# One-core attention and mixture-of-experts block: expert weights loaded into their own places and split there, and a last stage shared by VectorE and ScalarE

**Profiler page.** One profiled execution on the slowest core, in us unless ns is written; L12 is line 12 of the kernel. 1 busy time (PEld: TensorE's weight loads), 2 busy tenths in 40 slices (PEclk: granted clock), 3 DMA queues, 4 the chain that ended last, 5 costly groups with the idle time before them and its releaser, 6 DMA issues.

```text
span 689.6 us, 12671 instructions
## 1 busy us (share of the span) xinstructions
PE 552.6 (80%) x4116; PEld 419.9 (61%) x4116; DVE 463.2 (67%) x1134; ACT 366.2 (53%) x681; POOL 329.9 (48%) x342
## 2 busy tenths in 40 slices
PE   0567899898889889879889999868888999999300
PEld 0345564564556455443667888757777999999300
DVE  2786974788748983775497675516777666665288
ACT  1254489357762869038654533526667666666200
POOL 3456155025421444015253777752655677777521
PEclk9977999899998999799999999998999999999755
DMA  8996000000000000000210543645999788786692
GB/s 295 307 299 225 1 3 2 1 3 1 3 2 0 3 1 2 1 2 3 75 53 17 210 145 106 211 170 143 217 215 226 120 141 134 135 137 105 101 349 91
DMA packets 54702, 73.36 MB, mean 106 GB/s; under 512 B 4784, under 2 KB 48496, under 8 KB 54640
## 3 DMA queue, kind: packets, MB, share of 16 engines
q1 hardware_dynamic: 40192, 53.25, 25.3%
q0 software_dynamic: 14448, 19.31, 16.0%
HBM read 33.22 MB, written 39.12 MB: 105 GB/s over the span
## 4 chain that ended last, share of the span: by engine, by line
PE 26%; DVE 10%; issue 5%; ACT 4%; POOL 3%; DMA 2%; SPq 0%; DVEq 0%; POOLq 0%; ACTq 0%
PE gate_ps L1810 8%; PE y_ps L1833 6%; PE y_ps L1775 3%; POOL xs_dram L1189 3%; ACT w_all L1227 2%; PE gate_ps L882 2%; PE up_ps L882 2%; PE m_ps L1789 2%; DVE total L1644 1%; DVE total L1659 1%; PE up_ps L1821 1%; DMA added<-acc_dram 1%; DVE ystats L1646 1%; PE up_ps L1822 1%; DVE rxT_lo L1627 1%
## 5 line engine op out<-in xcount | busy, mean ns | idle before, releaser
L1201 POOL DMA_INDIRECT acc_dram<-yout,xin x79 | 121.7, 1541 | 67.1 <-ACT yout L1325 27.2
L633 DVE TENSOR_REDUCE nmax<-a_ps 128x2 f32<-128x768 f32 (+3 forms) x88 | 95.6, 1122 | 15.3 <-PE a_ps L781 14.9
L442 POOL TENSOR_SCALAR_AFFINE_SELECT probs<-probs 128x256 f32<-128x256 f32 (+1 forms) x96 | 48.4, 513 | 94.8 <-ACT probs L508 94.7
L508 ACT ACTIVATE probs<-a_ps 128x1024 f32<-128x1024 f32 (+1 forms) x96 | 81.3, 886 | 13.7 <-PE a_ps L803 12.4
L779 PE MATMUL a_ps<-KTt,QT 96*128 96x128 bf16 (+3 forms) x256 | 69.1, 342 | 18.7 <-DVE nmax L633 10.5
L1189 POOL DMA_INDIRECT xs_dram<-xrow,idx x64 | 66.4, 1038 | 29.6 <-issue 18.0
L1810 PE MATMUL gate_ps<-w_all,rxT_hi 128*128 x316 | 78.8, 331 | 1.3 <-DVE rxT_lo L1627 1.3
L409 POOL TENSOR_TENSOR rot<-rot,rest 128x512 f32<-128x512 f32 x16 | 21.9, 1369 | 86.0 <-DVE rest L605 86.0
L1833 PE MATMUL y_ps<-w_all,hT_hi 128*128 x237 | 57.3, 310 | 4.2 <-DVE hT_lo L1632 4.2
L779 PEld LDWEIGHTS a_ps<-KTt,QT 96*128 96x128 bf16 x256 | 26.8, 105 | 49.7 <-DVE nmax L633 27.2
L803 PE MATMUL a_ps<-QT,KTt 99*128 99x512 bf16 (+3 forms) x256 | 49.4, 302 | 7.2 <-DMA QT<-nT 3.0
(11 more groups left out here) (264 smaller groups left out, 1480.3 us busy)
## 6 DMA issues: line engine op xcount, KB each, us to landing
xs_dram<-zeros SPq DMA_DIRECT2D x1, 10783.5 KB, 38.6
xin<-xs_dram SPq DMA_DIRECT2D x79, 136.5 KB, 2.9
stage<-in_wex_dram SPq DMA_DIRECT2D x16, 608.0 KB, 5.2
acc_dram<-zeros SPq DMA_DIRECT2D x2, 2176.0 KB, 16.7
added<-acc_dram SPq DMA_DIRECT2D x8, 512.0 KB, 7.7
x_all<-in_x_dram SPq DMA_DIRECT2D x4, 512.0 KB, 6.7
acc_dram<-yst SPq DMA_DIRECT2D x4, 512.0 KB, 2.9
total<-acc_dram SPq DMA_DIRECT2D x4, 512.0 KB, 7.2
```

The source lines that it names most:

```text
L442: pool.affine_select(out=pr, in_=pr, pattern=[[0, nh], [1, P]], compare_op=ALU.is_ge, fill=0.0, base=0, channel_multiplier=-1).then_inc(ma ...
L508: nc.scalar.activation(dst, src, ACT.Exp, scale=float(DH) ** -0.5).then_inc(a_act, 1)
L633: nc.vector.tensor_reduce(nmax[:, i, h:h + nh].rearrange("p (b h) -> p b h", h=hb), src, AX.X, ALU.max, negate=True).then_inc(a_dve, 1)
L1201: pool.indirect_dma_start(out=acc[a][:, :], out_offset=bass.IndirectOffsetOnAxis(ap=xin[:, p % XIN, XROW - 1:XROW].bitcast(mybir.dt.uint32 ...
```

**Timings so far.**

| | before |
|---|---|
| time, median of 3 runs (lowest to highest) | 691.93 us (690.14 to 693.06) |
| profiled execution: its time, its span | 691.5 us, 689.6 us |
| busy share of the span: PE, DVE, ACT, POOL | 80%, 67%, 53%, 48% |
| page matmuls with the gate and up weights (L1810) on the chain that ended last | 8% |
| expert loads (`stage`), 608 KB each, median time to landing | 5.2 us |
| ScalarE's scaled copy of 128x256 (L1325), mean of one | 480 ns |
| last accumulator add lands on POOL's queue, first load of the last stage lands, span ends | about 651, 658, 689.6 us |

**Task.**

```python
def _L0_ffn_ref(...):
    router_logits = x @ gate_w.T
    routing_probs = jax.nn.softmax(router_logits)
    topk_w, topk_idx = jax.lax.top_k(routing_probs, K)      # K = 4 of E = 16
    topk_w = topk_w / topk_w.sum(axis=-1, keepdims=True)
    combine = (jax.nn.one_hot(topk_idx, E) * topk_w[..., None]).sum(1)
    shared = _silu_mul(x @ shared_gate_up.T, SI) @ shared_down.T      # SI = 704
    shared = shared * jax.nn.sigmoid(x @ shared_gate_vec.T)
    def step(acc, ew):
        w_gu, w_d, cw = ew
        h = _silu_mul(x @ w_gu.T, I)                        # I = 176
        return (acc + h @ w_d.T * cw[:, None], None)
    ...
    return (shared + sparse).reshape(orig_shape)

x = L0_attn_x                                               # (4, 512, 256)
x = x + _layernorm(_L0_attn_ref(_layernorm(x), Wq, Wk, Wv, Wo))
x = x + _layernorm(_L0_ffn_ref(_layernorm(x), ...))
```

**Modification.** Each expert is loaded into its own place: the 960 columns of the gate, up and first down weights go where the low part will stand, ScalarE casts from there into the high part's place, and VectorE subtracts in place. The remaining 256 columns go into one of three tail buffers. With the staging buffers gone and `yst` moved under `w_all`, `early` is 5. In the sparse stage cast and subtraction of an expert are spread over three pages (casts at even and odd p, subtractions one page later), and the first load into a place that the dense stage still used waits for the end of that stage. In the last stage the loads are issued from two queues; VectorE adds the accumulators and takes the statistics, ScalarE applies scale and shift, VectorE adds the residual for half a batch, and each half is stored by itself.

```diff
@@ -30,6 +30,7 @@
 XROW = D + E + 1
 XIN, YOUT, ACCS = 12, 6, 3
 PACE = 2
+TAILS = 3
 NEG = -1e30
 
 ALU = mybir.AluOpType
@@ -916,10 +917,29 @@
         hid_lo = sb("hid_lo", [P, 2, S], F32R)
         mix = sb("fmix", [P, TB, D])
         logT = sb("flogT", [P, S])
-        yst = sb("yst", [P, 2, TB, D])
         eprob = sb("eprob", [P, NT, GC])
         prob = sb("prob", [P, NT, E])
         count = sb("count", [P, 2, NT, E + E // 2])
+
+        w_top = t["w_base"] + E * WCOLS * 4
+        early = (w_top - nc.sbuf_base) // (WCOLS * 4)
+        ctx.enter_context(nc.sbuf_tensor("w_rest", [P, w_top - nc.sbuf_base], mybir.dt.uint8))
+        raw_w = nc.alloc_sbuf_tensor_at("raw_w", [P, SH - 1, GU + D], F32, offset=w_top - (SH - 1) * (GU + D) * 4)
+        tails = t["raw0"][:].rearrange("p (r n) -> p r n", r=TAILS)
+        yst = nc.alloc_sbuf_tensor_at("yst", [P, 2, TB, D], F32, offset=t["w_base"])
+        w_all = nc.alloc_sbuf_tensor_at("w_all", [P, E, WCOLS], F32R, offset=t["w_base"])
+
+
+        total = nc.alloc_sbuf_tensor_at("total", [P, NT, D], F32, offset=t["w_base"])
+        added = nc.alloc_sbuf_tensor_at("added", [P, ACCS - 1, NT, D], F32, offset=t["w_base"] + NT * D * 4)
...
-        stage = sb("stage", [P, 2, SCOLS])
...
@@ -1020,7 +1021,9 @@
         tab_ready = sem("tab_ready")
         scattered = [sem(f"scattered{i}") for i in range(PACE)]
 
-        stage_in = [sem(f"stage_in{i}") for i in range(2)]
...
@@ -1075,11 +1080,16 @@
 
         block = ctx.enter_context(nc.Block())
 
+        def load_sums(eng, b, which):
+
+            rows = slice(b * S, (b + 1) * S)
+            for a in which:
+                to = added[:, a - 1] if a else total
+                eng.dma_start(to[:, b * TB:(b + 1) * TB, :], acc[a][rows, :].rearrange("(n p) d -> p n d", p=P)
+                              ).then_inc(total_in[b], 16)
+
         @block.sync
         def _(sp):
-            def load_stage(i, src, cols):
-                sp.dma_start(stage[:, i % 2, 0:cols], src).then_inc(stage_in[i % 2], 16)
-
             for j in range(1, SH):
                 sp.dma_start(raw_w[:, j - 1], wsh_in[j]).then_inc(raw_in[j], 16)
                 if j == 2:
@@ -1088,9 +1098,15 @@
 
             def expert(k):
 
-                if k >= 2:
-                    sp.wait_ge(w_ready, k - 1)
-                load_stage(k, wex_in[bass.ds(which[k], 1)].rearrange("o p n -> (o p) n"), SCOLS)
+                if k == 0:
+                    sp.wait_ge(first_low, 2)
+                    sp.wait_ge(slo_done, SH - 2)
+                if k >= TAILS:
+                    sp.wait_ge(w_ready, k - TAILS + 1)
+                src = wex_in[bass.ds(which[k], 1)].rearrange("o p n -> (o p) n")
+                lane = expert_in[k % TAILS]
+                sp.dma_start(w_all[:, E - 1 - k, SCOLS:WCOLS].bitcast(F32), src[:, 0:LCOLS]).then_inc(lane, 16)
+                sp.dma_start(tails[:, k % TAILS, :], src[:, LCOLS:SCOLS]).then_inc(lane, 16)
 
             def store_shared(i):
...
@@ -1105,9 +1121,9 @@
             for k in range(0, E, 8):
                 which.extend(nc.values_load_multi_w_load_instructions(
                     order_i[0:1, k:k + 8], engines=[mybir.EngineType.SP], min_val=0, max_val=E - 1)[1])
-            for k in range(early + 2):
-
-                if k == 2:
+            for k in range(early):
+
+                if k == TAILS:
                     store_shared(1)
                     store_shared(2)
                 expert(k)
@@ -1121,23 +1137,25 @@
                 if q >= XIN:
                     sp.wait_ge(y_added[(q - XIN) % ACCS], 16 * ((q - XIN) // ACCS + 1))
                 sp.dma_start(xin[:, q % XIN, :], xs[q * P:(q + 1) * P, :]).then_inc(xin_in[q % XIN], 16)
-                k = early + 2 + (q - 6) // 2
-                if q >= 6 and q % 2 == 0 and k < E:
+                k = early + (q - 5) // 2
+                if q >= 5 and q % 2 == 1 and k < E:
+                    if k == early:
+                        sp.wait_ge(down_done, NSTEP)
+                        sp.wait_ge(tab_ready, 1)
+                        for i in range(2):
+                            sp.wait_ge(ysh_stored[i], 16 * (B // 2))
                     expert(k)
 
             for i in range(ACCS):
                 sp.wait_ge(y_added[i], 16 * len(range(i, PAGES, ACCS)))
             sp.wait_ge(r_y, PAGES)
             for b in range(B):
-                rows = slice(b * S, (b + 1) * S)
-                for a in range(ACCS):
-                    to = added[:, a - 1] if a else total
-                    sp.dma_start(to[:, b * TB:(b + 1) * TB, :], acc[a][rows, :].rearrange("(n p) d -> p n d", p=P)
-                                 ).then_inc(total_in[b], 16)
-            for b in range(B):
-                sp.wait_ge(y_out, b + 1)
-                sp.dma_start(out[:, b * TB:(b + 1) * TB, :], total[:, b * TB:(b + 1) * TB, :]).then_inc(out_stored, 16)
-            sp.wait_ge(out_stored, 16 * B)
+                load_sums(sp, b, range(0, ACCS, 2))
+            for h in range(2 * B):
+                sp.wait_ge(y_out, h + 1)
+                half = slice(h * TB // 2, (h + 1) * TB // 2)
+                sp.dma_start(out[:, half, :], total[:, half, :]).then_inc(out_stored, 16)
+            sp.wait_ge(out_stored, 16 * 2 * B)
 
         @block.gpsimd
         def _(pool):
@@ -1220,11 +1238,14 @@
                 nc.scalar.copy(sw_hi[:, i, :], raw[i]).then_inc(shi_done, 1)
 
             def expert_high(k):
-                if k == 0:
-                    act.wait_ge(first_low, 2)
-                    act.wait_ge(slo_done, SH - 2)
-                act.wait_ge(stage_in[k % 2], 16 * (k // 2 + 1))
-                nc.scalar.copy(w_all[:, E - 1 - k, 0:SCOLS], stage[:, k % 2, :]).then_inc(ehi_done, 1)
+
+                act.wait_ge(expert_in[k % TAILS], 32 * (k // TAILS + 1))
+                s = E - 1 - k
+                nc.scalar.copy(w_all[:, s, 0:LCOLS], w_all[:, s, SCOLS:WCOLS].bitcast(F32)).then_inc(ehalf_done, 1)
+
+            def expert_tail_high(k):
+
+                nc.scalar.copy(w_all[:, E - 1 - k, LCOLS:SCOLS], tails[:, k % TAILS, :]).then_inc(ehi_done, 1)
 
             def x2_high(i):
 
...
                     expert_high(n - EXPERT0)
+                    expert_tail_high(n - EXPERT0)
 
 
             act.wait_ge(down_done, NSTEP)
@@ -1324,8 +1346,24 @@
                         act.wait_ge(y_added[(q - YOUT) % ACCS], 16 * ((q - YOUT) // ACCS + 1))
                     nc.scalar.activation(yout[:, q % YOUT, :], y_ps[:, q % 2 * 2, :], ACT.Copy,
                                          scale=wsel[:, q // 2 % 4, q % 2:q % 2 + 1]).then_inc(r_y, 1)
-                if p >= 0 and p % 2 == 0 and early + p // 2 < E:
-                    expert_high(early + p // 2)
+                if p >= 2 and early + (p - 2) // 2 < E:
+                    if p % 2 == 0:
+                        expert_high(early + (p - 2) // 2)
+                    else:
+                        expert_tail_high(early + (p - 2) // 2)
+
+            for i in range(ACCS):
+                act.wait_ge(y_added[i], 16 * len(range(i, PAGES, ACCS)))
+            for b in range(B):
+                load_sums(act, b, range(1, ACCS, 2))
+            for b in range(B):
+                act.wait_ge(y_shift, b + 1)
+                for s in range(TB):
+                    i = b * TB + s
+                    ins = nc.scalar.activation(total[:, i, :], total[:, i, :], ACT.Identity,
+                                               bias=shift[:, b, s:s + 1], scale=rs[:, b, s:s + 1])
+                    if s % 2:
+                        ins.then_inc(y_scaled, 1)
 
         @block.vector
         def _(dve):
@@ -1542,12 +1580,19 @@
                                         ALU.subtract).then_inc(x2_lo, 1)
 
             def expert_low(k):
+
+                s = E - 1 - k
+                dve.wait_ge(ehalf_done, k + 1)
+                nc.vector.tensor_tensor(w_all[:, s, SCOLS:WCOLS], w_all[:, s, SCOLS:WCOLS].bitcast(F32),
+                                        w_all[:, s, 0:LCOLS].bitcast(F32), ALU.subtract).then_inc(emain_done, 1)
+
+            def expert_tail_low(k):
+
                 s = E - 1 - k
                 dve.wait_ge(ehi_done, k + 1)
-                nc.vector.tensor_tensor(w_all[64:P, s, LCOLS:SCOLS], stage[64:P, k % 2, LCOLS:SCOLS],
-                                        w_all[64:P, s, LCOLS:SCOLS].bitcast(F32), ALU.subtract)
-                nc.vector.tensor_tensor(w_all[:, s, SCOLS:WCOLS], stage[:, k % 2, 0:LCOLS],
-                                        w_all[:, s, 0:LCOLS].bitcast(F32), ALU.subtract).then_inc(w_ready, 1)
+                dve.wait_ge(emain_done, k + 1)
+                nc.vector.tensor_tensor(w_all[64:P, s, LCOLS:SCOLS], tails[64:P, k % TAILS, :],
+                                        w_all[64:P, s, LCOLS:SCOLS].bitcast(F32), ALU.subtract).then_inc(w_ready, 1)
 
             def hidden(n):
 
...
                     expert_low(n - EXPERT0)
```

(82 more changed lines are left out.)

**Forecast.** VectorE was taken to bound the sparse stage's first part, with its waits for ScalarE's cast and DMA engines 97% busy, and the last stage. Sum: 692 - 5 + 1 - 5.5 = 682.5 us; predicted 682 us, range 674 to 689.

**After the run.** New time over old: 0.9766, so faster.

The changed kernel takes 677.64 us (median, 674.7 to 678.29) against 692.78 us for the kernel before, measured side by side: ratio 0.9766, 95% interval 0.9733 to 0.9799, so 15.1 us or 2.3% less. The forecast was 682 us.

A forecast was written before the change was run, and what follows sets the result against it.

The forecast's parts named there:

- VectorE paces the first part of the sparse stage, by its work and its waits for the cast: Sparse stage, first part: VectorE busy 14.9 of 20 us, plus 1.3 us idle per expert for ScalarE's cast, fills the window.
- The subtraction behind its cast is worth 14 us at most, and I count a third of it, 5 us, because the DMA engines are 97% busy: Sparse stage: subtracting one page after the cast removes most of VectorE's wait; up to 14 us, counted as 5 us.
- Two more experts in the dense stage cost 1 us: Dense stage: splitting two more experts there gives 1 us back.
- Two experts' work leaves the sparse stage, eleven remain at up to 1.3 us each: Sparse stage: two experts' work moves to the dense stage; eleven remain, at 1.3 us each up to 14 us could go.
- The last stage saves 1.57 us a batch on VectorE and pays 1 us at its end: 5.5 us less: Last stage: one residual add saves 6.3 us over four batches; with early stores and about 1 us added, 5.5 us remain.
- The strongest way to a slower time: ScalarE waits in order for experts that land late: Sparse stage: DMA-limited, some 20 pages each lose 0.5 us more, giving about 696 us; chance of over 0.5% slower 0.06.

**Why the time fell, and where the forecast was off.**

**The main cause is that a closed loop of engines was broken, and that loads were issued far enough ahead to let the pages run.** Before, ScalarE cast an expert's weights and VectorE subtracted them within one page; both then held up the page's own splits, the down matmuls and the copy that the next cast stood behind, 5.26 us for two pages; in the changed kernel VectorE's own work for two pages takes 4.02 us, and that or TensorE's matmuls set the pace. Three measurements carry this:

- With cast and subtraction put back into one page, and everything else of the change kept, the kernel took 688.7 us instead of 677.6, only 3.4 us less than the kernel before beside it: 11 of the 15 us were gone, and the turn was 5.26 us again.
- With only the subtraction moved to the next page, the kernel before went from 692.1 to 687.0 us, 5.2 us less. ScalarE began to wait for expert loads (6.2 us in all, 0.5 before), and TensorE for the page loads behind them in the same queue (5.5 us beside its wait for the first page, none before).
- In the changed kernel with the subtractions in the page behind the casts, loads three experts deep gave 678.5 us and loads two deep 683.8 us, 5.3 us apart (in the traces the sparse stage is 4.6 us shorter and the dense stage 1.6).

So 5 us come from the loop alone and 5 us more from the third expert in flight, which is worth little until the loop is broken: before, ScalarE waited 0.5 us for loads in all, and with the loop put back the sparse stage was 2 us shorter than before though the loads were three deep. The new last stage gave 3.6 us in the trace. Together 5.2 + 5.3 + 3.6 = 14.1 of the 15.1 us; the three differences come from different kernels, so that they close so well is partly chance.

**The forecast, point by point.**

- *VectorE paces the first part of the sparse stage, by its work and its waits for the cast.* Right in mechanism: the waits went from 19.5 to 3.2 us. It was a loop through ScalarE and TensorE, which the chain of waits of the kernel before shows turn after turn, eleven in a row at 5.26 to 5.28 us; the busy sum alone (14.9 us of work and 5 of waiting in 20 us) had only hinted at it.
- *The subtraction behind its cast is worth 14 us at most, and I count a third of it, 5 us, because the DMA engines are 97% busy.* This term was mis-sized: the sparse stage fell by 10.8 us. The discount was taken from the share, and the share was no ceiling. The changed kernel moved 253 GB/s at a share of 1.04 in 480 to 500 us, where the kernel before moved 225 at 0.97. The Trainium skill, "Perfetto Trace Analysis", section "Identifying the Most-Contended Engine", warns that with 16 DMA engines their occupancy misleads. The trace agrees, by the two pairs of numbers just given. What the rows did say was that loads kept an engine waiting once, for 0.5 us, at pages of 2.6 us. Whether that would hold at shorter pages was the question to ask, and it turns on how early the next load may start, which the code answers in pages. With loads still two deep and only the subtraction moved, the gain was 5.2 us, the number of the forecast, but because loads came late and engines waited for them.
- *Two more experts in the dense stage cost 1 us.* They cost 0.4 us there. They also gained nothing that shows in the sparse stage: with five loaded but only three split in the dense stage the kernel took 676.7 us.
- *Two experts' work leaves the sparse stage, eleven remain at up to 1.3 us each.* The price of 1.3 us an expert held only inside the loop. Outside it VectorE's own work, 4.02 us for two pages, is about what TensorE needs for them (10 pages in 20 us undisturbed), and an expert more or less does not show.
- *The last stage saves 1.57 us a batch on VectorE and pays 1 us at its end: 5.5 us less.* The stage fell by 3.6 us. VectorE's share came out as forecast (1.29 us for scale, shift and residual of a batch where 2.81 stood), but the sum had no term for the loads issued from two queues. The first batch landed 7.7 us after the first issue instead of 6.7, and VectorE then waited 1.1 us for the second. With all loads from one queue the stage took 32.5 us, 6.0 less than before, close to the forecast. The Trainium skill, "DMA: Bandwidth & Descriptors", section "Issuing engines are not separate DMA queues", states that loads from several issuing engines share the same DMA engines and interleave, so that only issue time is saved. The trace agrees: the loads of all batches from the second queue ran beside the first batch's and delayed it by 1 us.
- *The strongest way to a slower time: ScalarE waits in order for experts that land late.* It happened once, for the last expert, whose load was issued at 513.0 us; the page loads ahead of it on the same queue had waited up to 3.4 us for accumulator adds, by the trace's view of that queue. ScalarE stood 3.1 us. That wait, and the clock that fell behind it (windows below), cost TensorE about 3 us, estimated from those windows: 1.85 us idle, then 10 matmuls fewer in 4 us than in the next 4, 1.25 us at the later rate. Whether it is why the stage stayed 3.5 us short of 14.3 is not shown: two runs in which ScalarE waited for no expert load had sparse stages of 168.4 us (subtractions in one page) and 167.1 us (two more experts split there), against 167.6. With loads two deep ScalarE waited eight times, 6.8 us in all.

The forecast's two errors (5.8 us too little in the sparse stage, 1.9 us too much in the last) partly cancel, and that 682 us came within 4.4 us of the time is in part luck; the range would have held with either error alone.

What stays open: loads in place and staging buffers were not compared at the same depth with nothing else changed; the sums above leave about 1 us for them, which is within the spread of the runs.

**What to carry to other kernels.**

Follow the chain of waits over a few periods before pricing a change: if the same engines come round in it, the period is the sum of the loop, and moving one link to the next iteration takes it out of the sum: here the period for two pages went from 5.26 to 4.02 us, about the 1.3 us that VectorE had waited for each cast. Then ask what becomes the next limit, in iterations: how many iterations lie between the event that frees a buffer and the first use of what is loaded into it, at the new, shorter period. When several transfers feed consumers in order, issue them in that order on one queue; here a second queue let later ones compete with the first, and the stage took 34.9 us instead of 32.5.

**What the runs showed of the hardware.**

A DMA share near 1 did not mean that no more could be moved: with one queue for the last stage the same kernel moved 270 GB/s at a share of 1.04 in 480 to 500 us, against 225 GB/s at 0.97 before:

```profile
480.00:500.00 20.00, 19.25 (x142) 18.64 (x141) 19.07 (x60) 17.34 (x47) 13.43 (x9) 1.00 1.04 270
```

A short stretch in which TensorE had nothing to do cost more than its length through the clock. Windows of the kernel after around the late expert (stretch, busy us of each engine, granted clock, DMA share, GB/s):

```profile
512.00:517.00 5.00, 5.00 (x40) 4.90 (x38) 4.69 (x16) 3.47 (x10) 3.57 (x4) 1.00 0.81 180
517.00:520.00 3.00, 1.90 (x11) 1.18 (x9) 0.07 (x2) 1.31 (x3) 1.50 (x1) 1.00 1.11 219
520.00:522.00 2.00, 1.25 (x8) 1.01 (x9) 2.00 (x5) 1.86 (x7) 1.41 (x1) 1.00 0.53 110
522.00:524.00 2.00, 2.00 (x10) 1.93 (x9) 1.85 (x8) 0.79 (x2) 1.68 (x2) 0.53 0.77 171
524.00:526.00 2.00, 2.00 (x12) 2.00 (x11) 1.30 (x4) 1.16 (x3) 1.54 (x1) 0.61 0.79 95
526.00:530.00 4.00, 4.00 (x32) 3.96 (x31) 2.44 (x10) 2.63 (x9) 3.00 (x2) 1.00 0.87 142
```

TensorE was busy 3.15 of 5 us from 517 to 522 us; from 522 to 526 us it was granted little more than half, which is close to the lower of its two levels (1.2 of 2.4 GHz), and ran 22 matmuls in 4 us where the next 4 us hold 32. Not every idle time did that: in the kernel before, TensorE was idle 2.8 of 20 us from 480 to 500 us at a granted clock of 1.00.
